# Scores of a block-diagonal attention step as two products of 64 rows in place of one of 128

## The edit

For all units but the last, whose halves keep the old form, each key head's product becomes two: one on partitions 0 to 63 with the 64 columns of batches 0 and 1, one on partitions 64 to 127 with the 64 columns of batches 2 and 3. Each is placed on its own half of TensorE's rows and writes 128 partitions x 64 columns into a bank of its own. The weights (the queries) keep their 128 columns. The row maxima are taken from both banks in one instruction over [128, 2, 16/2, 32]; the subtraction becomes two instructions, one for each bank, because the columns are now ordered by half, then by key head. The second bank is the one that served as the spare for the last unit's second half of transposes; that half moves to `xt_ps`, and unit 30's output projection from `xt_ps` to `o_ps`.

```diff
-        s_ps = bank("s_ps")
+        s_pair_ps = ctx.enter_context(nc.psum_tensor("s_pair_ps", [P, 2, 512], F32))
+        s_ps = s_pair_ps[:, 0]
...
-        spare_pt_ps = bank("spare_pt_ps")
...
-            return {UNITS - 2: xt_ps, UNITS - 1: qkv_ps[0]}.get(u, o_ps)
+            return qkv_ps[0] if u == UNITS - 1 else o_ps
...
-            return spare_pt_ps if half == 1 else pt_ps
+            return xt_ps if half == 1 else pt_ps
...
+            pair_scores = s_pair_ps[:, :, 0:G * P // 2].rearrange("p h (r s) -> p h r s", s=T)
...
+                if half is None:
+                    dve.tensor_reduce(max_sb[:, u % 2], pair_scores, AX.X, ALU.max).then_inc(max_done, 1)
+                    return
...
+                if half is None:
+                    for h in range(2):
+                        batches = slice(h * BU // 2, (h + 1) * BU // 2)
+                        last = dve.tensor_tensor(
+                            diff_sb[:, p, :, batches], pair_scores[:, h].rearrange("p (g b) s -> p g b s", g=G),
+                            max_sb[:, p, h * G * BU // 2:(h + 1) * G * BU // 2].rearrange("p (g b) -> p g b", g=G).unsqueeze(3).broadcast_to(
+                                [P, G, BU // 2, T]), ALU.subtract)
+                    last.then_inc(sub_done, 1)
+                    return
...
+                if half is None:
+                    for g in range(G):
+                        for h in range(2):
+                            rows = slice(h * P // 2, (h + 1) * P // 2)
+                            last = pe.matmul(s_pair_ps[:, h, g * P // 2:(g + 1) * P // 2],
+                                             q_t_sb[rows, p, g * J:(g + 1) * J].rearrange("p j t -> p (j t)"),
+                                             k_bd_sb[rows, p, g, h * BU // 2:(h + 1) * BU // 2].rearrange("p b s -> p (b s)"),
+                                             start=True, stop=True, tile_position=(h * P // 2, 0))
+                    last.then_inc(s_done, 1)
+                    return
...
+                if half == 1:
+                    pe.wait_ge(mod_done, UNITS)
...
-                if o_bank(u) is xt_ps:
-                    pe.wait_ge(mod_done, UNITS)
-                elif o_bank(u) is qkv_ps[0]:
+                if o_bank(u) is qkv_ps[0]:
```

## The program it belongs to

```python
# x: (128, 32, 256), D = 256, 16 heads of 16, 4 key/value heads, T = 32
h = (x - mu) * rsqrt(var + 1e-5) * (1.0 + scale[:, None, :]) + shift[:, None, :]
q = (h @ Wq.T)                      # 16 heads
c_kv = h @ Wkd.T                    # latent of 64
k, v = c_kv @ Wku.T, c_kv @ Wvu.T   # 4 heads each
q, k = rope(q), rope(k)
scores = einsum('bhtd,bhsd->bhts', q, k_exp) / sqrt(16)
attn = softmax(scores, axis=-1)     # the mask is nowhere set for T = 32
y = einsum('bhts,bhsd->bhtd', attn, v_exp)
out = x + y @ Wo.T
```

## Where the time went without the edit

| | |
|---|---|
| median of three runs | 160.28 us (159.64 to 160.43) |
| profiled execution, its own time | 159.74 us |
| its span | 158.0 us |
| mean granted TensorE clock | 1.000 |
| TensorE matmul busy | 151.8 us (96%) |
| TensorE weight load busy | 139.3 us (88%) |
| VectorE busy | 134.1 us (85%) |
| ScalarE busy | 109.9 us (70%) |
| GpSimd busy | 126.1 us (80%) |

### Its profile

The page is one execution under the profiler, slowest core; times in us unless marked ns, Lnnn a source line. Parts: engine busy times, 40 slices in busy tenths (PEclk is TensorE's granted clock), DMA queues, the critical chain, the costliest instruction groups (busy, mean ns, idle before and its releaser), DMA issues.

```text
span 158.0 us, 4112 instructions
## 1 busy us (share of the span) xinstructions
PE 151.8 (96%) x1050; PEld 139.3 (88%) x1050; DVE 134.1 (85%) x331; ACT 109.9 (70%) x353; POOL 126.1 (80%) x241
## 2 busy tenths in 40 slices
PE   7998899999999999999999999999999999998992
PEld 7954579889999999999999999999999999988891
DVE  1599978998888889888888888998888888978882
ACT  3248998988888888988888888898866654442210
POOL 7579798599999999998999999999999987872000
PEclk9999999999999999999999999999999999999999
DMA  5976111223233323333233332222211221222112
GB/s 162 293 240 182 19 23 19 50 50 87 76 79 82 86 51 85 82 83 86 53 82 83 83 82 80 52 49 50 52 44 24 50 50 46 51 51 54 42 37 100
DMA packets 28309, 12.04 MB, mean 76 GB/s; under 512 B 19008, under 2 KB 28160, under 8 KB 28288
## 3 DMA queue, kind: packets, MB, share of 16 engines
q1 hardware_dynamic: 27712, 11.21, 27.6%
q10 hardware_dynamic: 576, 0.59, 1.3%
HBM read 5.56 MB, written 4.19 MB: 62 GB/s over the span
## 4 chain that ended last, share of the span: by engine, by line
PE 84%; DVE 4%; POOL 3%; DMA 3%; issue 2%; ACT 1%; ACTq 1%; DVEq 0%; POOLq 0%
PE s_ps L882 17%; PE y_ps L960 17%; PE o_ps L945 15%; PE pt_ps L929 9%; PE qkv_even_ps L918 8%; PE qkv_odd_ps L918 8%; PE xt_ps L894 4%; DMA x_sb<-x 3%; PE qkv_odd_ps L909 3%; PE qkv_even_ps L909 2%; POOL k_rope_sb L359 1%; POOL h_sb L330 1%; DVE diff_sb L470 1%; DVE bn_sb L515 1%; PE xt_ps L945 1%
## 5 line engine op out<-in xcount | busy, mean ns | idle before, releaser
L370 POOL TENSOR_TENSOR q_rope_sb<-qk_sb,const_in_sb 128x512 f32<-128x512 f32 x29 | 37.3, 1285 | 0.0
L784 ACT ACTIVATE prob_t_sb<-pt_ps 128x512 f32<-128x512 f32 (+1 forms) x32 | 18.9, 592 | 21.6 <-PE pt_ps L929 21.6
L882 PE MATMUL s_ps<-k_bd_sb,q_t_sb 128*128 128x128 f32 x252 | 33.5, 276 | 0.1
L960 PE MATMUL y_ps<-v_bd_sb,prob_t_sb 128*128 128x68 f32 x252 | 32.1, 270 | 0.2 <-ACT prob_t_sb L784 0.2
L882 PEld LDWEIGHTS s_ps<-k_bd_sb,q_t_sb 128*128 128x128 f32 x252 | 30.7, 192 | 1.1 <-DVE q_t_sb L454 0.7
L960 PEld LDWEIGHTS y_ps<-v_bd_sb,prob_t_sb 128*128 128x128 f32 x252 | 30.9, 192 | 0.8 <-ACT prob_t_sb L784 0.4
L945 PE MATMUL o_ps<-w_o_sb,y_t_sb 128*128 128x256 f32 x120 | 30.9, 380 | 0.0
L945 PEld LDWEIGHTS o_ps<-w_o_sb,y_t_sb 128*128 128x128 f32 x120 | 21.9, 189 | 1.9
L470 DVE TENSOR_TENSOR diff_sb<-s_ps,max_sb 128x512 f32<-128x512 f32 (+1 forms) x32 | 21.7, 678 | 0.9
L463 DVE TENSOR_REDUCE max_sb<-s_ps 128x16 f32<-128x512 f32 (+1 forms) x32 | 20.8, 650 | 1.9 <-PE s_ps L882 1.7
L454 DVE STREAM_TRANSPOSE q_t_sb<-q_rope_sb 128x512 f32<-128x512 f32 x32 | 22.4, 699 | 0.0
(11 more groups left out here) (83 smaller groups left out, 263.2 us busy)
## 6 DMA issues: line engine op xcount, KB each, us to landing
out<-x_sb SPq DMA_DIRECT2D x32, 128.0 KB, 1.7
x_sb<-x SPq DMA_DIRECT2D x30, 128.0 KB, 2.1
k_bd_sb<-k_t_sb SPq DMA_DIRECT2D x124, 16.0 KB, 1.8
x_sb<-x ACTq DMA_DIRECT2D x2, 128.0 KB, 3.7
w_qkv_sb<-w_q_t SPq DMA_DIRECT2D x1, 256.0 KB, 4.5
w_o_sb<-w_o_t SPq DMA_DIRECT2D x1, 256.0 KB, 2.9
ada_sb<-ada_t SPq DMA_DIRECT2D x1, 192.0 KB, 3.0
ada_sb<-ada_t ACTq DMA_DIRECT2D x1, 192.0 KB, 3.2
```

What stands on the lines that cost most here:

```text
L370: pool.tensor_tensor(q_rope_sb[:, p].rearrange("p r s c -> p s r c"), qk_sb[:, p, 0:DQ].rearrange("p (r c) -> p r c", c=HD).unsqueeze(1).b ...
L784: act.activation(prob_t_sb[:, p].rearrange("p g q -> p (g q)")[:, cols], pt_bank(half)[:, cols], ACT.Exp, scale=SCALE).then_inc(exp_done, 1)
L882: last = pe.matmul(s_bank(half)[:, g * P:(g + 1) * P], q_t_sb[:, p, g * J:(g + 1) * J].rearrange("p j t -> p (j t)"), k_bd_sb[:, p, g].rea ...
L960: last = pe.matmul(y_blocks(half)[:, g // 2, g % 2], prob_t_sb[:, u % 2, g], v_bd_sb[:, u % V_BUFFERS, g], start=True, stop=True)
```

## Timing with the edit

Slower: a run takes 5.9% more time than it did.

The kernel takes 169.6 us (169.1 to 169.78, three runs) against 160.28 us: the ratio is 1.0588, with a 95% interval of 1.056 to 1.0616. It is slower by 9.3 us. The span of the profiled execution grew by as much, from 158.0 to 167.3 us, at a granted TensorE clock of 1.000 in both.

The account below looks back on a forecast made before the run. The prediction took TensorE to bound the kernel. Scores of 0.81 + 0.3 = 1.11 us against 0.90 gave 31 units x 0.21 = 6.5 us, and 160.3 + 6.5 about 167 us, range 157 to 189.

Parts of the forecast that it names:

- TensorE bounds the step, and VectorE's extra work costs nothing: Whole step: TensorE is busy in 96% of the span; VectorE's 2 x 0.42 in place of 0.69 us adds nothing.
- The two halves work at once, their loads too: Scores: both row halves multiply and load weights in parallel; serial loads, up to 191 us, got one chance in three.
- A record with few columns is held at 0.10 us by its weight load, so the scores fall from 0.90 to 0.81 us: Scores: loading 128 weight columns sets each record's time, so 8 slots of 0.10 us take 0.81 us against 0.90.
- Changing the height costs 0.3 us a unit: Scores: 64-row products add about 0.2 us, and entering them maybe 0.1 us more, 0.3 us in all.
- The sum: Scores over all changed units: 0.81 + 0.3 = 1.11 us against 0.90, 31 units x 0.21 = 6.5 us slower.
- The way to the other side: Scores: halves at once and a free height change give 0.81 us or less, 31 x 0.09 saved, 157.5 us.

## Looking back

### Why the prediction was right in direction and range, and where its sum missed

**Main cause.** The kernel became 9.3 us slower because its scores are now the only 64-row products in a stream of 128-row products that keeps TensorE busy without a gap, and across a change of height TensorE starts the next weight load 0.15 to 0.19 us later than between products of one height. Each step has two such changes and grew by 0.34 us, from 4.36 to 4.70 us. With half of the scores left out, products of 64 rows took 169.14 us and the same products on 128 rows 160.56 us, against 159.94 us for the kernel before on that chip: the height carries the loss, all but 0.6 us of it, which is hardly clear of noise. With four changes in a step instead of two, though with half as many 64-row records, the kernel took 178.11 us, so the price hangs on the changes. What in the engine holds the load back is not shown: the profile names no cause for the gaps.

**TensorE bounds the step, and VectorE's extra work costs nothing.** Right. The step has no gap on TensorE in either kernel. The two subtractions take 0.76 us in place of 0.69 (0.84 had been forecast), and the split subtraction and the new banks were in the kernel of 160.56 us. The second bank was written only in the kernel with both halves on 128 rows, where the step is longer by just the 0.89 us of eight more loads.

**The two halves work at once, their loads too.** Right; it had been left open at one chance in three that the loads would go one behind the other, for up to 191 us. Sixteen loads of 64 rows take 0.97 us, as eight of 128 rows did. With one half left out the time did not fall (169.14 us). With both halves on full height the loads did go one behind the other, 1.86 us, and the kernel took 186.25 us. This agrees with what the Trainium skill, "TensorEngine Tiling (Array Packing)", section Tiling Modes, states of different tiles loading and multiplying in parallel.

**A record with few columns is held at 0.10 us by its weight load, so the scores fall from 0.90 to 0.81 us.** This step failed, by 0.09 us a unit. The 0.81 us of the heads was read as the price of 68 columns, but it is only a group's distance to the next group's start, and that depends on the neighbour. With scores of 128 rows and 64 columns, the scores took 0.84 us and the heads 0.86, in sum 1.70 us against 1.71 us with 128 columns. The loads run at 0.11 us each (eight in 0.97 us, the last of them 0.19 us long: 0.78 / 7), whether 64 or 128 columns move. So a record with 128 moving columns took no longer than one with 64, and the zeros that the change does away with had cost nothing. The Trainium skill, "TensorE: Matmul & The Clock Gate", section Part 2: What happens when you issue a matmul, gives the load as the number of weight columns over 1.2 in ns, whatever the rows, which for 128 columns is an estimate of 107 ns; the trace's 0.11 us agrees, for 64 rows as for 128. That it is the load that holds the records is argued from this spacing; no run changed the number of weight columns.

**Changing the height costs 0.3 us a unit.** The mechanism was right and the size nearly so. It had been read from the only 64-row products of the setup, four records that took 0.64 us where 0.44 were due. Two changes cost 0.35 us a step (4.70 against 4.35 us at the same 8 records of 64 columns), and inside the scores a change cost about 0.15 us. The Trainium skill, "TensorEngine Tiling (Array Packing)", section Tiling Modes, states that changing the mode drains TensorE. The trace fits that: the first load behind a change begins 0.07 to 0.08 us ahead of the last matmul's end, where before it began 0.26 us ahead. As these ends are modelled, it does not prove it.

**The sum.** Forecast were 31 units at 0.21 us, 6.5 us, for 167 us. It is 29 units at 0.32 us, 9.4 us. Each unit costs more, 0.09 us because the narrower records gave nothing back and up to 0.05 us because the changes cost 0.35 and not 0.3 us. The first two units cost nothing; in the first 20 us TensorE still waits for other engines. The total is close, 2.6 us off in 169.6, but of the loss itself the sum missed nearly a third.

**The way to the other side.** The strongest case that had been made for a faster kernel was a free change of height, with shorter scores, for 157.5 us. But even without any change of height, eight records with half the moving columns reached only 160.56 us, level with the kernel before at best (1.0027, interval 1.0 to 1.0054): the shorter scores were not there to win.

### What to carry to other kernels

Read first whether a product is held by its moving columns or by its weight load: eight records took 0.97 us of loads with 128 and with 64 moving columns, so that cutting the moving side, zeros and all, saved nothing here. Splitting a contraction over row halves pays for products that would otherwise stand one behind the other (5.24 against 4.70 us a step here), not for ones that a block-diagonal operand already packs into one. And count the changes of height in a dense stream of products: each costs 0.15 to 0.19 us here, so a lone group of half-height products in every step has to save more than 0.35 us to break even; whether putting the heads into the same height beside the scores would pay is not shown.

### What the runs showed of the hardware that had not been expected

- Two float32 products on different row halves take the time of one, which had been left open: 8 records and 16 records of 64 rows both took 1.03 us to the next group's start.
- The price hangs on the change of height, not on how many products stand between: four changes around 4 records of 64 rows cost 0.63 us a step, two changes around 8 or 16 of them 0.35 us.
- The distance from one group's start to the next one's moves between neighbours: narrowing the scores to 64 columns shortened their own by 0.06 us and lengthened that of the unchanged heads by 0.05 us. The starts of the weight loads are steadier: 0.89 us from the scores' first to the heads' first with 128 and with 64 columns.
